# Convolution and attention over image channels: q and k stored as pairs of positions with 96 numbers side by side, written by ScalarE from four accumulators

**Profiler page.** How to read it: one execution, slowest core, us unless ns; L and a number is a source line. 1 busy time by engine, 2 the same in 40 slices (tenths; PEclk the granted TensorE clock), 3 DMA queues, 4 the chain that set the end, 5 groups by cost and what they waited for, 6 DMA issues and landing times.

```text
span 16423.6 us, 177667 instructions
## 1 busy us (share of the span) xinstructions
PE 14428.6 (88%) x68104; PEld 9216.9 (56%) x68104; DVE 11028.5 (67%) x18683; ACT 5597.6 (34%) x8880; POOL 2687.1 (16%) x1901
## 2 busy tenths in 40 slices
PE   8988899888998899988999888998889988899888
PEld 3566535665356654576545665456644576445764
DVE  8545976459764597645976459774587745877458
ACT  3333333333333333333333333333333333333333
POOL 0011400114001140011400114001230012300123
PEclk9989998899988999889998899998999989999899
DMA  2356513565125651266522655226552265521665
GB/s 73 77 148 182 138 46 75 153 176 138 48 73 163 167 138 50 70 168 165 134 53 67 178 156 133 55 67 176 160 132 54 65 182 158 130 53 65 182 161 127
DMA packets 1042977, 1943.86 MB, mean 118 GB/s; under 512 B 49187, under 2 KB 796067, under 8 KB 1041957
## 3 DMA queue, kind: packets, MB, share of 16 engines
q1 hardware_dynamic: 891556, 1192.72, 29.3%
q0 software_dynamic: 150528, 739.33, 16.0%
HBM read 1392.88 MB, written 503.32 MB: 115 GB/s over the span
## 4 chain that ended last, share of the span: by engine, by line
PE 62%; DMA 15%; DVE 14%; issue 6%; ACT 1%; SPq 1%; POOL 1%; POOLq 1%; DVEq 0%; ACTq 0%
PE bank L1231 18%; PE bank L1356 10%; DMA arena<-x_normed,idxr 10%; PE bank L1254 7%; PE bank L1306 5%; DVE arena L1144 5%; PE bank L1276 5%; DVE arena L1132 5%; PE bank L1263 4%; DMA arena<-x_normed 2%; PE bank L1403 2%; PE bank L1336 2%; DMA arena<-in_x 1%; DVE arena L1158 1%; PE bank L1215 1%
## 5 line engine op out<-in xcount | busy, mean ns | idle before, releaser
L1403 PE MATMUL bank<-arena,cst 128*128 128x380 f32 (+1 forms) x9120 | 3293.6, 506 | 571.1 <-DVE arena L1144 568.0
L938 DVE SCALAR_TENSOR_TENSOR arena<-arena,dwt 128x512 f32<-128x512 f32 x5376 | 3594.1, 747 | 0.0
L1231 PE MATMUL bank<-arena,diag 128*128 128x512 f32 x6912 | 3061.0, 597 | 0.0
L834 ACT ACTIVATE arena<-arena 128x1520 f32<-128x1520 f32 (+2 forms) x1152 | 1670.8, 1452 | 3159.3 <-DVE arena L1132 2833.7
L1403 PEld LDWEIGHTS bank<-arena,cst 128*128 128x128 f32 x9120 | 1746.5, 197 | 1716.7 <-DVE arena L1144 716.8
L1356 PE MATMUL bank<-arena 126*120 126x216 f32 x9728 | 1914.7, 358 | 579.3 <-ACT arena L808 303.4
L1132 DVE SCALAR_TENSOR_TENSOR arena<-arena,small 128x1520 f32<-128x1520 f32 (+2 forms) x1152 | 2001.0, 1775 | 592.3 <-DMA arena<-x_normed,idxr 366.7
L1231 PEld LDWEIGHTS bank<-arena,diag 128*128 128x128 f32 x6912 | 1277.1, 189 | 1777.8 <-issue 1771.3
L1356 PEld LDWEIGHTS bank<-arena 126*120 126x120 f32 x9728 | 1837.4, 190 | 627.9 <-issue 588.6
L647 POOL DMA_INDIRECT arena<-x_normed,idxr x896 | 1605.5, 1792 | 2497.8 <-DVE arena L1132 2368.8
L1144 DVE SCALAR_TENSOR_TENSOR arena<-arena 128x1520 bf16<-128x1520 f32 (+2 forms) x1152 | 1932.7, 1713 | 14.6 <-ACT arena L834 12.1
(11 more groups left out here) (170 smaller groups left out, 12093.0 us busy)
## 6 DMA issues: line engine op xcount, KB each, us to landing
arena<-x_normed SPq DMA_DIRECT2D x384, 756.0 KB
arena<-x_rows SPq DMA_DIRECT2D x160, 768.0 KB, 6.0
v_pieces<-arena SPq DMA_DIRECT2D x128, 768.0 KB, 3.3
arena<-v_pieces SPq DMA_DIRECT2D x192, 512.0 KB, 16.7
arena<-in_x SPq DMA_DIRECT2D x128, 768.0 KB, 6.0
x_rows<-arena SPq DMA_DIRECT2D x128, 768.0 KB, 4.3
x_rows<-arena POOLq DMA_DIRECT2D x32, 3072.0 KB, 15.7
arena<-in_x POOLq DMA_DIRECT2D x32, 3072.0 KB, 14.2
```

The lines of the kernel that those rows point to most:

```text
L834: nc.scalar.activation(rows(zz[at_ % 4])[:, r0:r1, kj:kj + WM], rows(yy[c % 2])[:, r0:r1, kj:kj + WM], ACT.Copy, bias=MAGIC if k % 2 == 0 ...
L938: ins = nc.vector.scalar_tensor_tensor(a, tap(t, j), dwt[:, t, j:j + 1], a, ALU.mult, ALU.add)
L1231: last = mm(bank[6 + q % 2][:, :], diag[:, t - 6, j, :], pre[:, t, j // 3:j // 3 + 4, j % 3:j % 3 + 128], start=(j == 0), stop=(j == 8))
L1403: last = mm(dst, wgt, rows(src)[:, a:z, kj:kj + WM], start=False, stop=False, skip_group_check=True)
```

**Timings so far.**

- median of 3 runs: 16400.78 us (16394.83 to 16419.06)
- profiled execution: 16425.3 us, span 16423.6 us
- mean granted clock of TensorE: 0.913
- busy: PE, DVE, ACT: 88%, 67%, 34%
- first image, first pass: products with `diag` of the last step end: about 410.4 us
- ScalarE reads the last tile of v, its store to DRAM is issued: 410.60 us, 411.59 us
- load of v issued: 414.84 us
- products of q and k (L1276), 512 records: 410.49 us to about 464.7 us
- VectorE takes their sums (L954): 464.75 us
- repeated products (L1294): 465.87 us, 4.56 us long
- attention matrix in place; the mix begins (L1306): 471.09 us
- first evictions of the mix begin: 473.18, 474.95, 476.69, 478.44 us
- granted clock 464 to 471, 471 to 480, 480 to 490 us: 1.00, 0.69, 0.50
- last tap of VectorE (L942), the taps before it (L938): 0.92 us, 0.75 us
- load of a block of x (in_x), issue to landing: 6.0 us

**Computes.**

```python
x = x + L0(gn(x))
def L0(x):                                     # (8, 128, 128, 192), 4 heads of 48
    qkv = einsum('bhwc,cd->bhwd', x, qkv_w)    # 576 channels
    qkv = depthwise_conv_3x3(qkv, dw_w)
    q, k, v = split(qkv, 3)                    # each reshaped to (b, 4, 48, h*w)
    q, k = l2_normalize(q), l2_normalize(k)    # over the positions
    attn = softmax(einsum('bncs,bnds->bncd', q, k) * temperature)
    out = einsum('bncd,bnds->bncs', attn, v).reshape(b, h, w, c)
    return einsum('bhwc,cd->bhwd', out, proj_w)
x = x + L1(gn(x))                              # nearest channels and folding, untouched by the change
```

**Modification.** The accumulators become four. VectorE writes the ninth tap into the accumulator as well, in place. ScalarE then copies every finished tile with four instructions (`turn`) into `qb` or `kb`, in an order in which two positions of all 48 channels, 96 numbers, stand next to each other; it signals `turned`, which VectorE awaits before it uses the accumulator again, and which TensorE, SyncE and the sums of squares await in place of `conv_done`. The five products of the identity with `w_lo`, whose results nothing reads, are gone.

```diff
-        acc = [arena[:, o0 + 512 * i:o0 + 512 * (i + 1)] for i in range(3)]
+        acc = [arena[:, o0 + 512 * i:o0 + 512 * (i + 1)] for i in range(4)]
...
+        def acc_of(tile):
+            return acc[2 * (tile // 2 % 2) + tile % 2]
...
-                    sp.wait_ge(S["conv_done"], 48 * (hp + 1))
+                    sp.wait_ge(S["turned"], 48 * (hp + 1))
                     load_v()
...
+                    def turn(n, t):
+
+                        act.wait_ge(S["conv_done"], 48 * hp + 6 * (n - 1) + t + 1)
+                        buf, c0 = (qb, kb)[t // 3], 6 * (n - 1)
+                        src = acc_of(6 * (n - 1) + t).rearrange("p (x g) -> p x g", x=2)
+                        by_pair = buf.rearrange("p (u c b) -> p c u b", c=CH, b=2)
+                        single = []
+                        for cl in range(3):
+                            g0, rho = (256 * cl - t % 3 + 2) // 3, (t - cl) % 3
+                            n_ = 86 if rho == 0 else 84
+                            u0 = (0, 43, 85)[rho]
+                            nc.scalar.activation(by_pair[:, c0 + cl:c0 + cl + 4:3, u0:u0 + n_ // 2, :],
+                                                 src[:, :, g0:g0 + n_].rearrange("p x (u b) -> p x u b", b=2), ACT.Copy)
+                            if rho:
+                                single.append((g0 + 84, 2 * (c0 + cl) + rho - 1))
+                        (ga, oa), (gb, ob_) = single
+                        o = 127 * 2 * CH + oa
+                        at0 = NQ * (t // 3) + o
+                        nc.scalar.activation(arena[:, at0:at0 + 12].rearrange("p (x y) -> p x y", x=2)[:, :, 0:ob_ - oa + 1:ob_ - oa],
+                                             src[:, :, ga:gb + 1:gb - ga], ACT.Copy).then_inc(S["turned"], 1)
...
-                                nc.scalar.activation(junk, buf[:, c * SEG:(c + 1) * SEG], ACT.Square,
+                                nc.scalar.activation(junk.rearrange("p (u b) -> p u b", b=2),
+                                                     buf.rearrange("p (u c b) -> p c u b", c=CH, b=2)[:, c, :, :], ACT.Square,
...
+                            if n > 1 and t in (0, 2, 4):
+                                turn(n - 1, t)
+                                turn(n - 1, t + 1)
...
                     for t in range(3):
-                        sort_v(STEPS - 1, t)
+                        turn(STEPS - 1, 2 * t)
+                        turn(STEPS - 1, 2 * t + 1)
+                        if t:
+                            sort_v(STEPS - 1, t - 1)
+                    sort_v(STEPS - 1, 2)
...
-                                        dst = (qb, kb)[t // 3][:, 1536 * (n - 1):1536 * n]
-                                        dst = dst.rearrange("p (r w c) -> p r w c", w=128, c=3)[:, :, :, t % 3]
-                                        nc.vector.scalar_tensor_tensor(dst, tap(t, 8), dwt[:, t, 8:9], a, ALU.mult, ALU.add).then_inc(S["conv_done"], 1)
+                                        nc.vector.scalar_tensor_tensor(a, tap(t, 8), dwt[:, t, 8:9], a, ALU.mult, ALU.add).then_inc(S["conv_done"], 1)
...
-                    pe.wait_ge(S["conv_done"], 48 * (hp + 1))
-                    qv = qb.rearrange("p (c u) -> p u c", u=SEG // 2)
-                    kv = kb.rearrange("p (c u) -> p u c", u=SEG // 2)
+                    pe.wait_ge(S["turned"], 48 * (hp + 1))
+                    qv = qb.rearrange("p (u c) -> p u c", c=2 * CH)
+                    kv = kb.rearrange("p (u c) -> p u c", c=2 * CH)
...
-                    for i in range(5):
-                        mm(bank[2][:, :], c_("ident"), w_lo[:, 0:512], start=True, stop=True)
```

More of the change, by code:

```diff
@@ L219, in motif_kernel @@
         o0 += 1536
-        acc = [arena[:, o0 + 512 * i:o0 + 512 * (i + 1)] for i in range(3)]
-        o0 += 3 * 512
+        acc = [arena[:, o0 + 512 * i:o0 + 512 * (i + 1)] for i in range(4)]
+        o0 += 4 * 512
         assert o0 <= ARENA, o0
@@ L317, in motif_kernel @@
                  "hb_loaded0 hb_loaded1 hb_loaded2 hb_loaded3 idx_ready crow_ready y_ready z_ready g_ready summed "
-                 "taken out_stored0 out_stored1 cnt_loaded pe_conv "
+                 "turned taken out_stored0 out_stored1 cnt_loaded pe_conv "
                  "sels_loaded dve_chain act_chain border_done").split()
@@ L691, in take_transposed @@
                                                  bias=gnp[:, 2 + c:3 + c]).then_inc(S["xt_ready"], 1)
+                    def turn(n, t):
[17 more added lines that the diff above has]
+                                             src[:, :, ga:gb + 1:gb - ga], ACT.Copy).then_inc(S["turned"], 1)
                     def squares(n, half):
-                        act.wait_ge(S["conv_done"], 48 * hp + 6 * n)
+                        act.wait_ge(S["turned"], 48 * hp + 6 * n)
                         for c in range(6 * (n - 1) + 3 * half, 6 * (n - 1) + 3 * half + 3):
@@ L916, in _ @@
                         for ts in ((0, 1), (2, 3), (4, 5)):
-                            summed = [0, 0, 0]
+                            summed = {}
                             def tap(t, j):
@@ L924, in _ @@
                                 for t in ts:
-                                    a = acc[t % 3].rearrange("p (r w) -> p r w", w=128)
+                                    tile = 48 * hp + 6 * (n - 1) + t
+                                    a = acc_of(tile).rearrange("p (r w) -> p r w", w=128)
                                     if j:
-                                        dve.wait_ge(S["dve_chain"], summed[t % 3])
+                                        dve.wait_ge(S["dve_chain"], summed[t])
                                     else:
                                         dve.wait_ge(S["pre_ready"], 81 * hp + 9 * n + t + 1)
[L930 to L934, removed]
+                                        dve.wait_ge(S["own_halo"], tile + 1)
+                                        if tile >= 4:
+                                            dve.wait_ge(S["turned"], tile - 3)
                                     if j == 0:
@@ L939, in _ @@
                                     else:
-                                        dst = (qb, kb)[t // 3][:, 1536 * (n - 1):1536 * n]
-                                        dst = dst.rearrange("p (r w c) -> p r w c", w=128, c=3)[:, :, :, t % 3]
-                                        nc.vector.scalar_tensor_tensor(dst, tap(t, 8), dwt[:, t, 8:9], a, ALU.mult, ALU.add).then_inc(S["conv_done"], 1)
+                                        nc.vector.scalar_tensor_tensor(a, tap(t, 8), dwt[:, t, 8:9], a, ALU.mult, ALU.add).then_inc(S["conv_done"], 1)
                                         if n < STEPS - 1:
-                                            dve.wait_ge(S["conv_done"], 48 * hp + 6 * (n - 1) + t + 1)
+                                            dve.wait_ge(S["conv_done"], tile + 1)
                                             move_own(t)
@@ L949, in _ @@
                                     chain[0] += 1
-                                    summed[t % 3] = chain[0]
+                                    summed[t] = chain[0]
                     dve.wait_ge(S["raw_done"], hp + 1)
```

**Effect.** The kernel needs nearly the same time, 0.16% less.

The changed kernel takes 16385.35 us (median of 20 runs, 16360.49 to 16406.11); the kernel before, in 20 runs, 16409.99 us. The ratio is 0.9984, with a 95% interval of 0.9978 to 0.9989: a gain of 25 us, 0.16%, where 67 us were forecast. The time lies inside the range that was stated, but the gain is less than half of the forecast one. The profiled execution took 16382.79 us, with a span of 16381.1 us and a mean granted clock of 0.896.

What follows compares the result with a forecast made beforehand. TensorE was taken to bound the convolution stage; behind it, faster q and k products gain only until v lands: 3.3 and 5 us, 8.4 us an image, times eight 67 us. Predicted 16334 us, range 16275 to 16408.

Steps and rivals of the forecast that it cites:

- The convolution stage: Stage ahead of the q and k products: TensorE sets the pace, busy 320 of 320 us, VectorE 294, ScalarE 125.
- VectorE's faster last tap: Convolution stage: the contiguous last tap falls from 0.92 to about 0.75 us and buys nothing.
- The four copies of a tile: Convolution stage: turning a tile takes ScalarE 1.2 us, 7 us a step of 39, and fits its idle time.
- The speed of the products: The 512 half-products of q and k: some 0.07 us each instead of 0.105, 35 us in place of 54.
- the five repeated products: Ahead of the attention matrix: they end with the softmax's own chain, at 470.4 us, so dropping them gains nothing.
- The cap: Start of the mix: it also needs v, so only 3.3 and 5 us are open, 8.4 us an image, 67 us in all.
- The named way to the other side: Loads of x start under v's load and delay it; each mix begins 2 us later, 16432 us; slower had chance 0.11.
- The idle TensorE ahead of the mix: Before the mix: idle time there costs nothing, as the mix runs at half clock mostly.
- evictions of the mix 1.75 us apart: Start of the mix: its first evictions, before the clock falls, are spaced like the later ones, 1.75 us apart.

**Why the prediction was right in its mechanism and wrong in its size.**

**The main cause.** The change makes the attention matrix ready 23 us earlier in each pass, and the load of v, which the mix also needs and which the change does not shorten, takes 20 of them back: the mix starts 2.96 us earlier. Before, the mix began 5.4 us after v's last packet, on average over the sixteen passes; after, 1.3 us. With v's load halved the changed kernel took 16052 us, 333 us less than the changed kernel itself, while the same halving in the kernel before left its time alone (16401 against 16410.6 us). That the gain comes from the products is shown by running all of the change except the new order of numbers: they took 53.9 us a pass again instead of 31.0, and the kernel 16405.6 us, no gain.

**The convolution stage: right on the time, wrong on how.** The prediction said that TensorE sets the pace there, that VectorE's faster last tap buys nothing, and that ScalarE has room. The faster tap did save VectorE 134 us of work over the run (702.3 to 568.6 us), but VectorE then waited 246.5 us for ScalarE to empty an accumulator, and ended the last convolution of the first pass at 405.6 us instead of 400.0. The last tap of the kernel before, then two groups of the changed kernel, show it (busy us, mean ns | idle before and who ended it):

```profile
L942 DVE SCALAR_TENSOR_TENSOR arena<-arena,dwt 128x512 f32<-128x512 f32 x768 | 702.3, 923 | 0.0
...
L972 DVE SCALAR_TENSOR_TENSOR arena<-arena,dwt 128x512 f32<-128x512 f32 x768 | 568.6, 746 | 0.0
...
L968 DVE TENSOR_SCALAR arena<-arena,dwt 128x512 f32<-128x512 f32 x768 | 347.3, 482 | 362.2 <-ACT arena L715 246.5 <-ACT arena L787 113.8
```

The four copies of a tile took ScalarE 0.82 us (starts at 405.01 and 405.83 us), not 1.2. The wait comes from the place of the copies in ScalarE's program, behind twelve sums of squares of about 0.55 us each; it used up most of a margin of 10 us that VectorE had on TensorE at the end of an image's first pass, and all of it at the end of the second, where TensorE waited for the last copy, 2.6 us in all eight images together.

**The speed of the products: right in direction, too small.** 0.07 us a record and 35 us a pass were forecast. At a granted clock of 1.00 a record took 0.043 us while they ran (318 of them in 13.67 us), against 0.105 before; the 512 records of a pass would take 22 us at that pace. The phase took 31.0 us for two reasons. TensorE stood still inside it, 6.2 us a pass on average, and after each stop the granted clock was 0.50 for some us, where a record took 0.080 us: nearly 3 us a pass more. The stops are in the timeline of TensorE:

```profile
426.09 8.31 PE L1306 MATMUL bank<-arena 64*96 64x96 f32 x128 [3.43 <-issue]
438.59 4.70 PE L1306 MATMUL bank<-arena 64*96 64x96 f32 x67 [4.19 <-issue]
```

The same records ahead of the first stop and after it (PE, PEld busy us (count), granted clock, DMA share, GB/s):

```profile
409.00:422.40 13.40, 13.40 (x316) 13.40 (x317) 1.00 0.75 139
426.10:431.70 5.60, 5.60 (x71) 5.60 (x72) 0.50 1.25 129
```

The stops come after the same record in the first pass of every image (317 and 445, so 128 apart; 404 in the second), and each ends 1.5 to 1.9 us after a packet of 16384 bytes of the instruction queue has landed, among the full DMA engines. With the five repeated products put back, which add ten records between the two passes, the stop in the second pass came after 394 records in all eight images, ten earlier, while those in the first pass stayed: they are tied to a place in the stream of instructions. The slow products never ran out of instructions; that the full DMA engines are what makes the packets late was not tested. The Trainium skill ("Runtime: NRT & Kernel Launch", section "Instruction fetch mechanics") says that an engine's instructions are brought in blocks of 16 KiB through a DMA queue of its own while it works on the ones before; the size agrees with the packets here. None of this costs time now, since the matrix is ready 19 us before v's last packet lands either way. On the reads themselves, the Trainium skill ("SBUF — State Buffer", section "Door 1: The DMA port swizzle") says that SBUF has lines of 16 bytes and that crossing to a new one costs; the trace agrees in direction, 311 ns for a weight load of 96 numbers 512 bytes apart and 162 ns for 96 side by side at the same granted clock of 1.00.

**The cap: the step that failed.** The prediction put 3.3 and 5 us a pass between the end of v and the start of the mix, 67 us in all, and called all of it gain. (Its own rows, 978 and 983.5 us, give 5.5 us for the second.) Over all sixteen passes the distance was even larger, 5.4 us on average or 87 us in all. But two terms were left out of the sum. The mix starts 1.3 us after v's last packet when it truly waits for it (1.2 us with the five repeated products put back): 21 us of the 87 can't be had. And v's last packet came 1.1 us later than before (2.1 us with those products put back): 18 to 33 us more. Of that, 0.8 us a pass is a later first packet. In the first pass of an image the load is issued 0.6 us later, and only with the new order of numbers, where the store of v ahead of it takes 3.9 us instead of 3.2; why, no run shows. In the second pass it is issued 0.9 us later already with the turning and the old order, where the last tile of v waits behind ScalarE's copies. The rest is a longer load (50.1 us before, 50.4 after, 51.3 with the products put back), which is within its scatter from pass to pass. What is left is 2.96 us a pass in one trace and 2.14 in the other, 47 and 34 us.

**What stays open.** The medians show 25 us for the changed kernel and 42 us with the products put back, where the traces promise 47 and 34. The prediction had put the repeated products at nothing; with them the median was 17 us lower, 8 us by the ratios to the kernel before, and the trace shows no place where they help: the mix starts 0.8 us later with them and runs at the same pace. The stretches that the change doesn't touch differ by some 38 us between two traces of the kernel before with the whole and with half of the load of v, and v's load, whose length varies from 48.0 to 54.0 us between passes, now sets the pace; no run separates the two further.

**The rest.** The named way to the other side, that the loads of x start under v's and hold it up by 6 us, did not happen: they do start there, 2.5 to 4.2 us before v's last packet ends, but they are the ones that wait, 13.2 us to landing instead of 5.3 in the first pass. The load of v took 50.4 us a pass with them beside it, and 50.5 us in the run with the old order of numbers, where none of them started before v had landed. The idle TensorE ahead of the mix costs nothing, as said: the mix took 55.7 us a pass with a granted clock of 0.50 from its start, and 55.8 us before with 0.53. The prediction rested this on evictions of the mix 1.75 us apart before the clock falls, which is misread: in the first pass the clock fell at 474.38 us, so only the first of those distances lies mostly ahead of the fall. The conclusion holds all the same: in the kernel before those of the mix start 0.225 us apart at a granted clock of 1.00 (206 of them) and 0.218 us at 0.50, so their pace doesn't follow the clock.

**What to carry to other kernels.**

Before crediting a speed-up on one engine, look for the next thing that the same consumer waits for, and measure its end in every pass, not in one: here the second input came 5 us ahead of the first and took 20 of 23 us back. Subtract from that distance the reaction time from the last packet to the first instruction, and whatever the change itself delays on the other path. Reordered stores for dense reads are worth it for TensorE (0.105 to 0.043 us a record here), but the next change belongs to the load in packets of 512 bytes: half of it away is 333 us.

**What the runs showed of the hardware.**

- A stream of short matmuls stood still, beside full DMA engines, until a 16384-byte packet of the instruction queue had landed: stops of 2.7 to 6.0 us. At 0.105 us a record there was no stop, at 0.043 us there were one or two in every pass, always at the same record.
- The stops cost more than their length: the granted clock was 0.50 after them, for 5.7 and 3.4 us of running in the first pass, and a record took 0.080 us there instead of 0.043. These short matmuls follow the clock, unlike those of the mix.
- The load of v moved at about 125 GB/s with the DMA engines full, the load of x in packets of 1536 bytes at about 370 GB/s right behind it.
- The pace of the mix was the same at both levels of the granted clock: its records start 0.225 us apart at 1.00 and 0.218 us at 0.50 (2.4 and 1.2 GHz) in the kernel before, and 0.218 us in the changed kernel, where the clock is 0.50 from the start. Its weight loads take 311 ns at either level.
